# Layer 2's self-attention moved from the second pipeline stage to the first

### Which function is being tuned?

```python
# layer 0: linear attention; layer 1: 16 heads of width 8, 256 x 256 scores, mean and standard deviation
x = _L0_xattn_ref(x, ctx_2048, ...)
x = _L1_xattn_ref(x, mask, ctx_2048, mask, ...)

# layer 2: 16 heads of width 16, 128 x 128 scores
def attention(q, k, v, mask):
    scores = einsum('bhqd,bhkd->bhqk', q, k) / sqrt(HD)
    scores = scores * mask - 10000.0 * (1.0 - mask)
    probs = softmax(scores, axis=-1)
    return einsum('bhqk,bhkd->bhqd', probs, v)
ln_out = layernorm(hidden_states, ln1_s, ln1_b)
q, k, v = split(ln_out @ w_qkv + b_qkv, 3, axis=-1)
x = hidden_states + merge_heads(attention(q, k, v, ltor_mask)) @ w_ao + b_ao        # self-attention
ln_out = layernorm(x, ln2_s, ln2_b)
q = ln_out @ w_q + b_q
k, v = split(encoder_states @ w_kv + b_kv, 2, axis=-1)
x = x + merge_heads(attention(q, k, v, cross_mask)) @ w_co + b_co                   # cross-attention
x = x + gelu(layernorm(x, ln3_s, ln3_b) @ w1 + b1) @ w2 + b2

# layer 3: token mixing, 32 recurrences of 8 x 8 state over 128 tokens, group norm, gated feed-forward
x = _L3_xattn_ref(x, ctx_2048, ...)
```

### What does the change do?

Stage A gets layer 2's self-attention as its end, in PA and in memory that layer 1 has done with (AREA_A, X1, OT, MN, MF); stage B begins with the cross-attention. The attention functions take the stage `a` as an argument and are used by both stages; semaphores and small buffers come in two sets. AMONG is new: among other places, the 16 `s` phases of the first batch stand in one run behind one turn of the cross-attention's second batch, and the self-attention's phases stand beside the last phases of B. The stacks of layer 1 are padded: the maxima move from row 73 to row 96, the scores read 96 rows and the shifted scores all 128. The first four weight loads have a semaphore of their own. The masks' fills are made once (self) and after the cross-attention's normalisation (cross).

```diff
-ROW_MAX = ROW_MASK + 1
+ROW_MAX = 96
 K_SCORES = ROW_MAX
-K_SHIFTED = ROW_MAX + NSPLIT
...
-CHAIN = {"dve_a": 32, "dve_b": 25, "act_b": 2}
+CHAIN = {"dve_a": 35, "dve_b": 22, "act_b": 2}
...
-        QT = AREA_B[:, 0:1024].rearrange("p (t n) -> p t n", t=HT)
-        KT = AREA_B[:, 1024:1536].rearrange("p (c n) -> p c n", c=2)
-        SM = AREA_B[:, 2048:4096].rearrange("p (h k) -> p h k", h=H2)
+        QT = [A[:, 0:1024].rearrange("p (t n) -> p t n", t=HT) for A in (AREA_A, AREA_B)]
+        KT = [A[:, 1024:1536].rearrange("p (c n) -> p c n", c=2) for A in (AREA_A, AREA_B)]
+        CT2 = [A[:, 1536:1792].rearrange("p (c n) -> p c n", c=2) for A in (AREA_A, AREA_B)]
+        RB2 = [A[:, 1792:2048].rearrange("p (c n) -> p c n", c=2) for A in (AREA_A, AREA_B)]
+        SM = [A[:, 2048:4096].rearrange("p (h k) -> p h k", h=H2) for A in (AREA_A, AREA_B)]
         PT2 = SM
+        RBT = [MF[:, 0, :].rearrange("p (c n) -> p c n", c=2), AREA_B[:, 4096:4352].rearrange("p (c n) -> p c n", c=2)]
...
+        LNT_A, LNT = X1, sb("LNT", [P, 2, T])
+        V2 = [OT[:, :, :].rearrange("p (b y) (h d) -> p b (y h) d", b=PAIR, d=2 * D2), sb("V2", [P, PAIR, H2, 2 * D2])]
...
+        XH_A = MN[:, :, :].rearrange("p (b q) n -> p b (q n)", b=PAIR)
...
-        XH = SX
+        XH = [XH_A, SX]
+        LN_OUT = [LNT_A, LNT]
...
+        PX = [PA, PB]
...
-        for a in range(2):
-            PHASES_B += layer_ln(a) + [("q", a), ("kv", a)] if a == 0 else [("ln", 1), ("kv", 1), ("hat", 1), ("q", 1)]
-            for u in (2 * a, 2 * a + 1):
-                PHASES_B += [("score", u, 0)] + ([("tail", u - 1)] if u % 2 else []) + [("score", u, 1), ("exp", u, 0), ("exp", u, 1)]
-                PHASES_B += [("norm", u)] + [("turn", u, n) for n in range(3)] + [("ctx", u, 0), ("ctx", u, 1)]
-            PHASES_B += [("tail", 2 * a + 1)]
+        for a, phases in enumerate((PHASES_A, PHASES_B)):
+            phases += layer_ln(0) + [("q", 0), ("kv", 0)] if a == 0 else [("ln", 1), ("kv", 1), ("hat", 1), ("q", 1)]
+            for b in range(PAIR):
+                phases += [("score", a, b, 0)] + ([("tail", a, 0)] if b else []) + [("score", a, b, 1)]
+                phases += [("exp", a, b, 0), ("exp", a, b, 1), ("norm", a, b)] + [("turn", a, b, n) for n in range(3)]
+                phases += [("ctx", a, b, 0), ("ctx", a, b, 1)]
+            phases += [("tail", a, 1)]
         PHASES_B += layer_ln(2) + [("ff", k) for k in range(4)] + ["ff2"]
...
-        AMONG = ((2, ('ln', 0)), (1, ('hat', 0)), (1, ('exp', 0, 0)), (1, ('norm', 0)), (1, ('turn', 0, 2)),
-                 (2, ('hat', 1)), (1, ('q', 1)), (1, ('score', 2, 0)), (2, ('norm', 2)), (1, ('turn', 2, 0)),
-                 (2, ('turn', 2, 2)), (1, ('ctx', 2, 0)), (1, ('ctx', 2, 1)), (2, ('score', 3, 0)), (1, ('tail', 2)),
-                 (2, ('score', 3, 1)), (1, ('turn', 3, 1)), (3, ('ctx', 3, 0)), (1, ('tail', 3)), (5, ('ln', 2)),
-                 (2, ('hat', 2)), (3, ('ff', 0)), (2, ('ff', 1)), (1, ('ff', 2)), (4, ('ff', 3)), (4, 'ff2'),
-                 (1, ('ln', 3)), (3, 'xi'), (3, 'tx'), (2, ('mix', 0)), (5, ('mix', 2)), (1, 'td1'), (2, 'r3'),
-                 (5, ('spread', 0, 1)), (1, ('spread', 1, 0)), (7, ('spread', 1, 1)), (1, 'sum'), (1, 'bonus'),
-                 (4, 'centre'), (1, 'gvar'), (2, 'og'), (1, ('ln', 4)))
+        AMONG = ((5, ('ln', 1)), (1, ('q', 1)), (16, ('turn', 1, 1, 0)), (1, ('turn', 1, 1, 2)), (4, ('ln', 2)),
+                 (5, ('hat', 2)), (6, ('ff', 0)), (1, ('ff', 1)), (1, ('ff', 2)), (3, ('ff', 3)), (3, 'ff2'),
+                 (2, ('ln', 3)), (5, 'xi'), (1, 'tx'), (2, ('mix', 0)), (1, ('mix', 1)), (1, ('mix', 2)), (1, ('mix', 3)),
+                 (3, 'td1'), (1, 'v3'), (1, 'r3'), (2, 'ruk'), (1, ('spread', 0, 0)), (11, ('spread', 0, 1)),
+                 (7, ('spread', 1, 0)), (1, ('spread', 1, 1)), (1, 'g3'), (2, 'bonus'), (1, 'centre'), (4, 'og'), (3, 'wo'),
+                 (5, ('ln', 4)), (1, ('hat', 4)), (3, 'xk'), (2, 'fr'), (6, 'fv'))
...
+                sp.dma_start(QS[ROW_MASK:ROW_MASK + 1, :, :], KS[ROW_MAX:ROW_MAX + 1, :, :]).then_inc(ones_in, 16)
...
+            yield from pool_attention(pool, it, 0)
+            pool.wait_ge(res_ready[0], due(res_ready[0], it, 2))
+
+        def pool_attention(pool, it, a):
+            for b in range(PAIR):
+                fill = CFILL[:, b, :] if a else SFILL[:, :]
+                for i in range(2):
+                    yield ("score", a, b, i)
+                    for g in (half_at(b, i), half_at(b, i) + 1):
+                        hs = slice(4 * g, 4 * g + 4)
+                        pool.wait_ge(sc_masked[a], due(sc_masked[a], it, 4 * b + 2 * i + g % 2 + 1))
+                        nc.gpsimd.tensor_tensor(SM[a][:, hs, :], SM[a][:, hs, :], fill.unsqueeze(1).to_broadcast([P, 4, C]),
+                                                ALU.add).then_inc(sc_filled[a], 1)
...
         def pool_stage_b(pool, it):
...
+            yield from pool_attention(pool, it, 1)
...
-            nc.gpsimd.memset(KS[64:96, :, :].bitcast(mybir.dt.uint32), ONES).then_inc(ones_ready, 1)
-            nc.gpsimd.memset(QS[64:96, :, :].bitcast(mybir.dt.uint32), ONES).then_inc(ones_ready, 1)
+            nc.gpsimd.memset(KS[64:128, :, :].bitcast(mybir.dt.uint32), ONES).then_inc(ones_ready, 1)
+            nc.gpsimd.memset(QS[64:128, :, :].bitcast(mybir.dt.uint32), 0).then_inc(ones_ready, 1)
...
+            yield from act_attention(act, it, 0)
...
+        def act_attention(act, it, a):
+            ps = PX[a]
+
...
+            for b in range(PAIR):
+                for i in range(2):
+                    yield ("exp", a, b, i)
+                    for g in (half_at(b, i), half_at(b, i) + 1):
+                        act.wait_ge(sc_nmax[a], due(sc_nmax[a], it, 4 * b + 2 * i + g % 2 + 1))
+                        for h in range(4 * g, 4 * g + 4):
+                            n = head_at(h)
+                            last = nc.scalar.activation(SM[a][:, h, :], SM[a][:, h, :], ACT.Exp, bias=NMX2[a][:, h:h + 1],
+                                                        accum_out=RS2[a][:, n:n + 1])
+                        last.then_inc(sc_exp[a], 1)
...
+            yield from act_attention(act, it, 1)
...
+            yield from dve_attention(dve, it, 0, step, X2, X2)
...
+        def dve_attention(dve, it, a, step, src, to):
+            v = nc.vector
+            ps = PX[a]
+
...
+            def meanwhile():
+                add_bias(dve, it, a, step, src, to, ("b_ao", "b_co")[a])
+                if a:
+                    values()
+                else:
+                    v.memset(V2[0][:, :, :, :], 0.0)
+
+            if isinstance(it, int) and a == 0:
+                dve.wait_ge(wb_in, 16 * 4)
+                v.tensor_scalar(SFILL[:, :], SMASK[:, :], -1.0, 10000.0, ALU.add, ALU.mult)
+            yield from dve_ln(dve, it, a, step, src, (("ln1_s", "ln1_b"), ("ln2_s", "ln2_b"))[a], meanwhile)
+            yield ("q", a)
+            if a:
+                dve.wait_ge(cross_in, due(cross_in, it, 16))
+                step(v.tensor_scalar(CFILL[:, :, :], CMASK[:, :, :], -1.0, 10000.0, ALU.add, ALU.mult))
...
+                for i in range(2):
+                    yield ("score", a, b, i)
+                    g = half_at(b, i)
+                    dve.wait_ge(sc_mm[a], due(sc_mm[a], it, 2 * b + i + 1))
+                    for k in (g, g + 1):
+                        masked(k).then_inc(sc_masked[a], 1)
+                    if b and i == 0:
+                        yield from tail(b - 1)
+                    for k in (g, g + 1):
+                        dve.wait_ge(sc_filled[a], due(sc_filled[a], it, 4 * b + 2 * i + k % 2 + 1))
+                        maxima(k)
+                    if b and i == 0:
+                        residual(b - 1)
+                for n in (0, 2):
+                    yield ("turn", a, b, n)
+                    if n:
+                        dve.wait_ge(sc_exp[a], due(sc_exp[a], it, 4 * b + 4))
+                        v.reciprocal(RR2[a][:, :], RS2[a][:, :]).then_inc(rr_ready[a], 1)
...
+            yield from tail(1)
+            residual(1)
+            dve.wait_ge(res_ready[a], due(res_ready[a], it, 2))
...
+            yield from dve_attention(dve, it, 1, step, X2, X3)
...
-                            last = mm(PA[:, u % 2, k * N:(k + 1) * N], KS[0:K_SHIFTED, h, o:o + 128],
-                                      QS[0:K_SHIFTED, h, b * N:(b + 1) * N], start=True, stop=True)
+                            last = mm(PA[:, u % 2, k * N:(k + 1) * N], KS[:, h, o:o + 128],
+                                      QS[:, h, b * N:(b + 1) * N], start=True, stop=True)
...
+            yield from pe_attention(pe, it, 0)
...
+        def pe_attention(pe, it, a):
+            mm, tr = nc.tensor.matmul, nc.tensor.transpose
+            ps = PX[a]
+            kv = ENC if a else LNT_A
```

(112 more changed lines are left out.)

482 lines of the change are left out of this document (186 added, 296 removed).

### Where does the old version spend its time?

How to read it: one execution, slowest core, us unless ns; L and a number is a source line. 1 busy time by engine, 2 the same in 40 slices (tenths; PEclk the granted TensorE clock), 3 DMA queues, 4 the chain that set the end, 5 groups by cost and what they waited for, 6 DMA issues and landing times.

```text
span 952.7 us, 11368 instructions
## 1 busy us (share of the span) xinstructions
PE 674.8 (71%) x3912; PEld 469.1 (49%) x3912; DVE 545.8 (57%) x1089; ACT 348.7 (37%) x940; POOL 128.0 (13%) x116
## 2 busy tenths in 40 slices
PE   4267587777897487778896587768896666576664
PEld 2012265556465365556464465546464445454543
DVE  4192365767577365777577365676487354523562
ACT  2005454433642254433541254434441344441111
POOL 4000022220101022220201022210201031301100
PEclk9555676768998687778998687778898777677876
DMA  3670043000000132000000132000000000000000
GB/s 97 163 289 1 2 101 67 1 3 3 1 2 6 39 78 68 1 2 3 1 2 6 39 79 67 1 3 2 1 1 6 11 1 1 0 1 0 1 0 12
DMA packets 13578, 27.69 MB, mean 29 GB/s; under 512 B 2540, under 2 KB 11788, under 8 KB 12428
## 3 DMA queue, kind: packets, MB, share of 16 engines
q1 hardware_dynamic: 9168, 16.78, 7.6%
q10 hardware_dynamic: 3648, 9.55, 2.8%
q0 software_dynamic: 704, 0.59, 0.3%
HBM read 21.41 MB, written 5.51 MB: 28 GB/s over the span
## 4 chain that ended last, share of the span: by engine, by line
PE 40%; issue 26%; DVE 19%; POOL 7%; ACT 4%; DMA 2%; ACTq 0%; SPq 0%; POOLq 0%; DVEq 0%
PE PB L1161 6%; POOL AREA_B L442 6%; PE PB L1147 5%; PE PA L1104 3%; PE PB L1243 3%; PE PB L1312 3%; DVE MX L699 3%; PE PA L1090 2%; PE PB L1229 2%; DVE AREA_B L932 2%; ACT AREA_B L569 2%; PE PB L1301 2%; DVE AREA_B L926 1%; PE PB L1140 1%; DVE XI L951 1%
## 5 line engine op out<-in xcount | busy, mean ns | idle before, releaser
L569 ACT ACTIVATE AREA_B<-AREA_B,NMX 128x128 f32<-128x128 f32 x256 | 99.0, 388 | 98.4 <-DVE NMX L846 98.4
L699 DVE TENSOR_REDUCE MX<-PA 128x2 f32<-128x512 f32 x128 | 81.1, 681 | 44.8 <-PE PA L1065 44.4
L519 ACT ACTIVATE AREA_A<-PA 128x512 f32<-128x512 f32 x128 | 70.6, 594 | 75.2 <-PE PA L1090 74.7
L1216 PE MATMUL PB<-ident,AREA_B 128*128 128x128 f32 x256 | 64.6, 425 | 46.7 <-ACT AREA_B L569 46.7
L1065 PE MATMUL PA<-KS,QS 73*128 73x256 bf16 x256 | 58.1, 353 | 35.2 <-DMA QS<-q_parts 22.6
L442 POOL TENSOR_TENSOR AREA_B<-AREA_B,SFILL 128x512 f32<-128x512 f32 x32 | 39.8, 1264 | 314.0 <-DVE AREA_B L840 314.0
L1216 PEld LDWEIGHTS PB<-ident,AREA_B 128*128 128x128 f32 x256 | 49.3, 221 | 61.5 <-ACT AREA_B L569 59.4
L846 DVE TENSOR_REDUCE NMX<-AREA_B 128x4 f32<-128x512 f32 x64 | 43.6, 685 | 36.6 <-POOL AREA_B L442 36.6
L1090 PE MATMUL PA<-QS,KS 76*128 76x256 bf16 x256 | 50.5, 311 | 17.5 <-ACT AREA_A L519 13.6
L442 POOL TENSOR_TENSOR AREA_B<-AREA_B,CFILL 128x512 f32<-128x512 f32 x32 | 39.9, 1267 | 144.3 <-DVE AREA_B L840 144.3
L1065 PEld LDWEIGHTS PA<-KS,QS 73*128 73x128 bf16 x256 | 24.0, 115 | 63.1 <-issue 30.4
(11 more groups left out here) (223 smaller groups left out, 1315.4 us busy)
## 6 DMA issues: line engine op xcount, KB each, us to landing
KS<-k_parts SPq DMA_DIRECT2D x12, 384.0 KB
QS<-q_parts SPq DMA_DIRECT2D x12, 384.0 KB
k_parts<-AREA_A SPq DMA_DIRECT2D x20, 128.0 KB, 2.4
W<-in_w_ff_dram ACTq DMA_DIRECT2D x2, 1024.0 KB, 11.6
W<-in_w_dram ACTq DMA_DIRECT2D x1, 2048.0 KB, 16.6
q_parts<-AREA_A SPq DMA_DIRECT2D x12, 128.0 KB, 2.4
WH<-in_wh_dram ACTq DMA_DIRECT2D x1, 1536.0 KB, 6.7
CTX<-in_ctxt_dram SPq DMA_DIRECT2D x4, 256.0 KB, 2.9
```

The source lines that it names most:

```text
L519: nc.scalar.activation(PT[:, u % (2 * G), :, :], PA[:, u % 2, :], ACT.Exp).then_inc(t_exp, 1)
L569: last = nc.scalar.activation(SM[:, h, :], SM[:, h, :], ACT.Exp, bias=NMX2[:, h:h + 1], accum_out=RS2[:, n:n + 1])
L699: v.tensor_reduce(MX[:, b, :, h], PA[:, u % 3, :].rearrange("p (q k) -> p q k", q=2), AX.X, ALU.max).then_inc(s_max, 1)
L1216: last = tr(PB[:, h // 4, (h % 4) * C:(h % 4 + 1) * C], SM[:, h, :], ident[:, :])
```

### What were the times without the change?

| | |
|---|---|
| median of three executions | 952.35 us (950.53 to 956.38) |
| profiled execution, its own time | 954.39 us |
| span of the profile | 952.7 us, 11368 instructions |
| PE busy | 674.8 us (71% of the span), 3912 matmuls |
| DVE busy | 545.8 us (57%) |
| ACT busy | 348.7 us (37%) |
| POOL busy | 128.0 us (13%) |
| mean granted TensorE clock | 0.771 |
| chain that ended last | PE 40%, issue 26%, DVE 19%, POOL 7%, ACT 4% |

### Faster or slower?

The edit cost 2.2% of the run time.

The changed kernel takes **974.76 us** (median of four executions, 973.60 to 976.18). The kernel before, run beside it, takes 953.57 us. The ratio is 1.0224, with a 95% interval of 1.0196 to 1.0253. The change made the kernel slower, by 2.0 to 2.5%.

The account below looks back on a forecast made before the run. Bound in the three trips by stage B's dependent chain: 44.3 + 75.4 + 47.5 = 167.2 us, plus 13.9 and part of 10.9, about 190 us a trip against 210.4, saving 61 us. Forecast 890 us, between 845 and 927.

Parts of the forecast that it names:

- the term added to the trip's path: In each loop trip: 13.9 us plus up to 10.9 us, mostly hidden, on a 167.2 us path, giving about 190 us.
- the 13.9 us: In each loop trip: the old stretch of a 210.4 us trip over stage B alone, 196.5 us, carried over unchanged.
- the sixteen maxima: Ahead of a copy the cross-attention waits for: up to 16 x 0.681 = 10.9 us a trip, most expected hidden.
- Bound by the chain, not by an engine: In the three trips: stage B's dependent steps set the time, 196.5 us alone against 210.4 us a trip.
- The ends cancel: First stage A grows and last stage B shrinks by the self-attention's 47.5 us, so gain comes only from the trips.
- The overlap hides at most the rest of layer 3: At each trip's end: self-attention, 47.5 us, stands beside B's last 29.3 us, which can hide at most that.
- The padding of layer 1's stacks: In layer 1's stacks in stage A: the padding was priced at nothing.
- The way to the slower side: Self-attention and B's last steps wait in turn, nothing hidden: 210.4 + 10.9 us a trip, 985 us; slower by over 1%: 0.05.

### Why was the prediction wrong?

The main cause of the measured outcome: layers 0 and 1 of the next pair of batches (stage A), which lay beside the whole of layers 2 and 3 of the pair before (stage B), were squeezed beside the cross-attention, the feed-forward and the first part of layer 3. In the second of the three trips that stretch grew from 126.6 to 158.2 us. The overlap of the self-attention with the end of layer 3 saved 24.7 us, less than the growth of 31.6, and the trip went from 211.7 to 218.3 us (the means of the three went from 211.1 to 217.2). With the self-attention run behind layer 3, so that nothing new was overlapped, the kernel took 1040.5 us and the mean trip 241.2 us in place of 211.1: the squeeze, with what else the change brought, costs about 30 us a trip, and the overlap gives back 24.0 of them.

**The step that failed** is the term added to the trip's path. The prediction took 167.2 us for cross-attention, feed-forward, first part of layer 3 and self-attention alone, and added the 13.9 us by which a trip of the kernel before is longer than stage B alone, plus at most a part of the 10.9 us of the sixteen maxima: about 190 us. So it added 23 us. Measured: 217.2 us a trip, which is 50.0 us over the path. The 13.9 us had been read where A's layers 0 and 1 had 196.5 us of B's chain beside them; the change left them 119.7 (44.3 + 75.4). In the second trip (218.3 us) the excess is 51.1 us. Of it 38.5 lie in the parts that hold layers 0 and 1 (158.2 us in place of 119.7 alone; before, 126.6, which was 6.9 over). Another 9.6 lie in the last stretch: the sum took it as 47.5 us, with all of layer 3's rest hidden, and it took 57.1. The last 3.0 are the gap between trips. A surcharge read under one overlap isn't a constant that moves with the path. Three trips at 27 us each are 82 of the 85 us that the prediction missed by.

**Why that stretch grows**, as far as the runs separate it:

- Layer 3 to group norm's input, 52.8 to 65.2 us, is full. PE is busy 90% of it in both kernels, and it got 350 matmuls in place of 316. At the clock of before, 0.97, the 350 took 60.0 us in one trip of the run with the self-attention behind layer 3: about 7 us are the added work. The other 5 us are the clock, 0.87 in the changed kernel, where all three trips took 65.2 us. That PE's time sets this stretch shows in the same 350 matmuls at other clocks. At 0.97, 0.92, 0.87 and 0.85 (the second and fourth with the padding undone) PE was busy 52.7, 55.2, 58.4 and 60.4 us, and the stretch took 60.0, 62.0, 65.2 and 67.5 us: PE's busy time plus 6.8 to 7.3 us each time. With half of layer 1's product of probabilities and values left out, the stretch took 58.2 us at 0.94 and the kernel was 22 us faster; by the times at 0.92 and 0.97 about 3 of the 7.0 us are the missing work, as an estimate, and the others the clock. The Trainium skill (Perfetto Trace Analysis, section "Identifying the Most-Contended Engine") warns that matmul busy time is a poor measure of how near to its limit TensorE is; the 90% alone would therefore prove nothing, and it is the stretch's following PE's time that does.
- The cross-attention, 48.3 to 65.0 us, isn't full: PE is busy 46.2 of 65.0 us. With none of A's phases beside it, it took 48.1 us. The clock was no lower there than before, 0.74 against 0.72. The fixed order makes the two stages wait for each other: the layer norm's reciprocal stands behind A's copies, and 9.65 us of maxima stand ahead of another. The first scores came 18.8 us after the start in place of 8.0. About 4 of these 10.8 us are there without A too, because the keys and values now wait for a copy that used to be made in the self-attention; alone, the cross-attention takes 47.9 us where it took 44.3. No run put that copy back. An order that favours the cross-attention brought it to 63.1 us and the kernel to 966.4 us; no order that was tried brought it near 48 without a greater loss behind it (with A's work moved out of it, the stretch to group norm's input went from 158.2 to 183.5 us).
- The feed-forward adds 2.6 us.

**"Bound by the chain, not by an engine"** was wrong for the place where A's work went. Over a whole trip of before PE is busy 76% (161.8 of 211.7 us), but in layer 3 to group norm's input it was already at 90%. There was slack in the parts that the change took away from A, where PE was busy 39.1 of the self-attention's 50.3 us and 17.5 of the last 31.5, and in the cross-attention (36.3 of 48.3), which A kept.

**What held.** The ends cancel: the first stage A grew by 43.1 us, the last stage B shrank by 42.3. The overlap hides at most the rest of layer 3, 29.3 us: it hid 24.7, though the sum let it hide all. The padding of layer 1's stacks, priced at nothing, costs nothing that can be seen: without it the kernel took 977.3 us, 1.0183 [1.0103, 1.0263] times the kernel before, where the changed kernel has 1.0224.

**The maxima.** The prediction priced the sixteen score maxima that the new order puts in one run, ahead of a copy that the cross-attention waits for, at up to 10.9 us a trip, mostly hidden. The sixteen take 9.65 us, and they hold up a reciprocal that the cross-attention needs by 8.6 us. With the maxima spread the kernel took 960.3 us, 14 less or 4.8 a trip, within the bound. But in the second trip of the execution that was profiled, the slowest of ten, only 1.7 us of the gain lay in the cross-attention and 5.3 in layer 3, where the clock rose to 0.97, and its third trip had neither gain. So what they cost by the wait itself is not settled.

**The way to the slower side** that the prediction named, 985 us, was near the measured 974.8 by luck: it let self-attention and B's last steps hide nothing, while they hid 24.7 us; the loss came in the cross-attention and layer 3.

**Open:** how much of the cross-attention's 16.7 us the head of A and the maxima each cost the kernel, since the edits don't add up (978.1 us with the head spread, 960.3 with the maxima, 980.5 with both); and whether another order would beat the kernel before. Only some were tried.

### What carries over to other kernels?

When work moves from one pipeline stage to another, what counts is the room that the other stage's remaining work is left with, part by part: list for each part which work lies beside it before and after, and the busy share of the fullest engine in that part, not in the whole loop. A surcharge for overlap ("a trip is only 14 us longer than the chain alone") holds for that overlap; here the parts that kept layers 0 and 1 took 38.5 us more than alone, where the same parts had taken 6.9 more. On engines with one fixed order, a run that undoes the overlap alone shows whether the loss is in the new neighbours or in the old ones.

### What did the runs show of the hardware?

The granted clock moved the time in ways that the edits don't suggest. Leaving out matmul work made the kernel before slower (962.6 against 954.9 us), with the clock in layer 3 at 0.91 in place of 0.97. Fourteen matmuls whose results nobody reads, added to each stage B, made the changed kernel 7 us faster (967.6 us), with the clock in layer 3 at 0.97 in all three trips; six made the kernel before 7 us slower, with 3.2 us of PE of their own in each stage B. The same 350 matmuls of layer 3 took 65.2 us in all trips of the changed kernel, and 65.2, 60.0 and 65.2 us in the three trips of one execution of the run with the self-attention behind layer 3. The two levels are 1.2 and 2.4 GHz, 0.50 and 1.00 in the rows. Windows of 4 us in after, layer 3 (columns as above): by its records PE is busy throughout, in the 4 us ahead of the fall as well, and the clock is 1.00, then 0.56, 0.50 and 0.66.

```profile
483.30:487.30 4.00, 4.00 (x31) 2.27 (x24) 1.77 (x5) 1.90 (x5) 1.11 (x1) 1.00 0.00 0
487.30:491.30 4.00, 4.00 (x24) 1.65 (x25) 1.66 (x5) 1.04 (x2) 2.68 (x3) 0.56 0.00 0
491.30:495.30 4.00, 4.00 (x20) 1.81 (x20) 1.71 (x5) 0.38 (x1) 1.45 (x2) 0.50 0.00 0
495.30:499.30 4.00, 4.00 (x26) 2.52 (x19) 0.44 (x2) 0.00 (x0) 1.04 (x1) 0.66 0.00 0
```

In the run with the self-attention behind layer 3, about the same place of the same code (12 us into layer 3), in its second trip, it stays at 1.00:

```profile
506.20:510.20 4.00, 4.00 (x25) 2.41 (x18) 2.17 (x5) 1.87 (x4) 1.26 (x1) 1.00 0.00 0
```

The Trainium skill (TensorE: Matmul & The Clock Gate, section "What's actually happening") says that a gate halves the array's clock by default and that its being busy lifts it. The layer 3 with the unread matmuls agrees with that (clock 0.87 to 0.97), though other runs reached 0.97 in single trips without them; the 12 us at a mean clock of 0.57 under a PE busy by its records (487.30 to 499.30) do not, and what set them off wasn't found.
